# Bucketed attention with a mixture of experts: another order of the attention units among the projection jobs

## What was changed

The plan of a turn is written anew. In chunks 1 to 3 the values of the previous chunk's last unit come behind the first two v jobs instead of at the end of their own chunk, and the output projection comes in two halves, apart from each other; each half waits only for the units of its own sequence. "To keys" of a chunk's last unit stands among the kr jobs. In chunk 3 the sort matrix is cut into three steps ("shift", "exp", "scale"), and its feats, logits, k and q jobs are dealt out differently; the last turn, which has no jobs, gets its output projection in halves too. The hooks of the layer norm move to other steps. No instruction's work or shape changes.

```diff
--- before.py
+++ after.py
@@ -93,62 +93,74 @@
 
 
 
-NEXT_AFTER = {("softmax", 0): [("next norm", "stats")], ("softmax", 8): [("next norm", 0)], ("values", 8): [("next norm", 1)],
+NEXT_AFTER = {("softmax", 0): [("next norm", "stats")], ("softmax", 8): [("next norm", 0)], ("softmax", 9): [("next norm", 1)],
               ("softmax", 10): [("next bias",)]}
 NORM_AFTER = {("softmax", 1): [("ffn norm", "x1")], ("values", 1): [("ffn root", 0)], ("softmax", 3): [("ffn norm", "scale y")],
-              ("values", 3): [("ffn norm", "y")], ("softmax", 4): [("ffn base",)], ("values", 4): [("ffn norm", "of y")],
-              ("values", 5): [("ffn root", 1)], ("softmax", 7): [("ffn norm", "scale rows")],
-              ("values", 6): [("ffn norm", "rows")], ("values", 7): [("at", 0), ("at", 1)], ("values", 8): [("gates",), ("gating", "shift")],
-              ("to keys", 10): [("gating", "exp")],
+              ("softmax", 4): [("ffn norm", "y"), ("ffn base",)], ("softmax", 5): [("ffn norm", "of y")], ("values", 5): [("ffn root", 1)],
+              ("softmax", 6): [("ffn norm", "scale rows")],
+              ("softmax", 7): [("ffn norm", "rows")], ("values", 7): [("at", 0), ("at", 1)],
+              ("values", 8): [("gates",), ("gating", "shift")], ("to keys", 9): [("gating", "exp")],
               ("softmax", 11): [("gating", "choose")], ("values", 11): [("prefix",), ("gating", "locate")],
               ("softmax", 13): [("gating", "slots")], ("softmax", 14): [("dispatch", 0, 4)],
               ("softmax", 15): [("dispatch", 4, 8)]}
 
 
-def plan(chunks, following):
...
+def units(c):
+
+    return [{kind: (kind, 4 * c + k) for kind in ("scores", "softmax", "to keys", "values")} for k in range(4)]
+
+
+def chunk_for_sorted(c, last_of_inputs):
+
+    u0, u1, u2, u3 = units(c)
+    nxt = c + 1
+    v, k, kn, vr, q, kr = ([(name, nxt, n) for n in range(4)] for name in ("v", "k", "kn", "vr", "q", "kr"))
+    steps = [u0["scores"], v[0], v[1], u0["softmax"]]
+    if c:
+        steps += [("values", 4 * c - 1), v[2], v[3], ("out", c - 1, 0), u1["scores"], k[0], k[1], u1["softmax"], u0["to keys"],
+                  ("out", c - 1, 1), k[2], k[3], u2["scores"], u0["values"], u1["to keys"], u2["softmax"], ("rt", nxt),
+                  kn[0], kn[1], vr[0], vr[1], u3["scores"], u1["values"], u2["to keys"], u3["softmax"]]
+    else:
+        steps += [v[2], v[3], u1["scores"], k[0], k[1], u1["softmax"], u0["to keys"], k[2], k[3], ("rt", nxt), u2["scores"],
+                  u0["values"], kn[0], kn[1], u1["to keys"], u2["softmax"], vr[0], vr[1], u3["scores"], u1["values"],
+                  u2["to keys"], u3["softmax"]]
+    steps += [kn[2], kn[3], vr[2], vr[3], q[0], q[1], u2["values"], q[2], q[3]]
+    if last_of_inputs:
+        steps += [("xt", 0), ("xt", 1)]
+    steps += kr[0:2] + [u3["to keys"]] + kr[2:4]
+    if last_of_inputs:
+        steps.append(("next x",))
+    return steps
+
+
+def chunk_for_next_turn():
+
+    c = CHUNKS - 1
+    u0, u1, u2, u3 = units(c)
+    v, k, q = ([(name, 0, n) for n in range(4)] for name in ("v", "k", "q"))
+    feats, logits = [("feats", g) for g in range(3)], [("logits", g) for g in range(2)]
+    return [u0["scores"], v[0], v[1], u0["softmax"], ("values", 4 * c - 1), v[2], v[3], ("out", c - 1, 0), u1["scores"],
+            feats[0], feats[1], u1["softmax"], u0["to keys"], ("out", c - 1, 1), feats[2], k[0], u2["scores"], u0["values"],
+            logits[0], logits[1], u1["to keys"], u2["softmax"], ("R", "shift"), k[1], k[2], u3["scores"], u1["values"],
+            ("R", "exp"), u2["to keys"], u3["softmax"], ("R", "scale"), k[3], q[0], u2["values"], q[1], q[2], u3["to keys"], ("out", c, 0), q[3],
+            u3["values"], ("out", c, 1)]
+
+
+def last_chunk():
+
+    c = CHUNKS - 1
+    u0, u1, u2, u3 = units(c)
+    return [u0["scores"], ("values", 4 * c - 1), ("out", c - 1, 0), u0["softmax"], u1["scores"], ("out", c - 1, 1), u0["to keys"],
+            u1["softmax"], u2["scores"], u0["values"], u1["to keys"], u2["softmax"], u3["scores"], u1["values"],
+            u2["to keys"], u3["softmax"], u2["values"], ("out", c, 0), u3["to keys"], u3["values"], ("out", c, 1)]
+
+
+def plan(following):
 
     steps = []
-    for c in chunks:
...
+    for c in range(CHUNKS - 1):
+        steps += chunk_for_sorted(c, following and c == CHUNKS - 2)
+    steps += chunk_for_next_turn() if following else last_chunk()
     ahead = NEXT_AFTER if following else {}
     return [s for step in steps for s in [step] + ahead.get(step, []) + NORM_AFTER.get(step, [])]
 
@@ -157,7 +169,7 @@
 
     four = range(4)
     return ([("v", 0, n) for n in four] + [("feats", g) for g in range(3)] + [("k", 0, n) for n in four] +
-            [("logits", 0), ("logits", 1), ("R",)] + [("q", 0, n) for n in four])
+            [("logits", 0), ("logits", 1), ("R", "shift"), ("R", "exp"), ("R", "scale")] + [("q", 0, n) for n in four])
 
 
 class Banks:
@@ -437,7 +449,7 @@
         return cols.rearrange("p (t r) -> p t r", r=ROW)[:, :, 0:D]
 
 
-    FIRST, TURN, LAST = first_plan(), plan(range(CHUNKS), True), plan(range(CHUNKS), False)
+    FIRST, TURN, LAST = first_plan(), plan(True), plan(False)
     before_first = {"full": 0, "act": 0, "dve": 0}
     before_turns = Banks(FIRST, before_first).total()
     per_turn = Banks(TURN, before_first).count
@@ -708,7 +720,7 @@
                         act.wait_ge(mixed_loaded, it * 768 + 768)
                     g = step[1]
                     empty(step, feats_t[:, g * 512:g * 512 + 512], bank(banks, step))
-                elif kind == "R":
+                elif step == ("R", "exp"):
                     emptied(act, banks, ("logits", 1))
                     nc.scalar.activation(r_exp[:, :], r_exp[:, :], ACT.Exp).then_inc(r_exped, 1)
                 elif kind == "v":
@@ -813,7 +825,7 @@
                 ins.then_inc(r_link, 1)
                 dve.wait_ge(r_link, it * R_LINKS + (R_LINKS + k + 1))
 
-            def sort_matrix():
+            def shifted_logits():
 
                 lw = [bank(banks, ("logits", g))[:, 0:(b - a) * 64].rearrange("p (h v) -> p h v", v=BUCKETS)
                       for g, (a, b) in enumerate(hs)]
@@ -826,6 +838,9 @@
                     nc.vector.scalar_tensor_tensor(
                         r_exp[:, a * 64:b * 64].rearrange("p (h v) -> p h v", v=BUCKETS), lw[g], 0.0,
                         view(rstat, 0, P, a, [[1, b - a], [0, BUCKETS]]), ALU.max, ALU.subtract).then_inc(work_dve, 1)
+
+            def sort_matrix():
+
                 dve.wait_ge(r_exped, it + 2)
                 re3 = r_exp[:, :].rearrange("p (h v) -> p h v", v=BUCKETS)
                 rlink(2, nc.vector.tensor_reduce(rsum, re3, AX_X, ALU.add))
@@ -955,7 +970,9 @@
                     nc.vector.memset(live[:, :], 1.0)
 
             for step in steps:
-                if step[0] == "R":
+                if step == ("R", "shift"):
+                    shifted_logits()
+                elif step == ("R", "scale"):
                     sort_matrix()
                 elif step[0] == "gating" and step[1] != "exp":
                     gating(step[1])
@@ -1191,8 +1208,7 @@
                     last.then_inc(work_full, 1)
                 elif kind == "out":
                     c, n = step[1:]
-                    if n == 0:
-                        pe.wait_ge(o_done, it * UNITS + (4 * c + 4))
+                    pe.wait_ge(o_done, it * UNITS + (4 * c + 3 + n))
                     w = free_bank(step)
                     for t in range(4):
                         for pp in range(2):
```

More of the change, by code:

```diff
@@ L105 @@
               ("softmax", 15): [("dispatch", 4, 8)]}
-def plan(chunks, following):
-    def four(name, c):
-        return [(name, c, n) for n in range(4)]
-    steps = []
-    for c in chunks:
[L117 to L151, removed]
```

## The computation

```python
q = _merge_heads(x @ w_q, h)
k, v = jnp.split(x @ w_kv, 2, axis=-1)
...
blk = _look_around(_bucketed(lk.reshape(B1, t, dh), buckets), -1.0)
dots = jnp.einsum('bnie,bnje->bnij', blq, blk)
...
local_out = jnp.einsum('bnij,bnje->bnie', attn, blv).reshape(b, lh, t, dh)
...
feats = jnp.concatenate([bq.sum(2), bk.sum(2)], axis=-1)
R = jax.nn.relu(jnp.einsum('bud,bdv->buv', feats, W))
R = jax.nn.softmax(R, axis=-1)
bk_r = jnp.einsum('buv,bvtd->butd', R, bk)
bv_r = jnp.einsum('buv,bvtd->butd', R, bv)
bk2 = jnp.concatenate([bk_r, bk], axis=2)
bv2 = jnp.concatenate([bv_r, bv], axis=2)
dots2 = jnp.einsum('buie,buje->buij', bq, bk2) * dh ** (-0.5)
attn2 = jax.nn.softmax(dots2, axis=-1)
sink_out = jnp.einsum('buij,buje->buie', attn2, bv2).reshape(b, sh, t, dh)
...
return out @ w_out + b_out
```

## The kernel as it stood

| | |
|---|---|
| time, median of 3 runs | 843.4 us (842.02 to 846.7) |
| profiled execution: time, span | 847.01 us, 845.3 us |
| TensorE busy | 745.0 us, 88% of the span |
| VectorE, ScalarE, GpSimd busy | 461.6, 425.9, 217.2 us |
| second turn, 214 to 380 us: TensorE, VectorE, ScalarE busy | 150.34, 102.70, 90.61 of 166 us |
| TensorE's waits of transposes for p_wide of GpSimd | 23.4 us in 23 waits |
| TensorE's granted clock over the span | 0.952 of full speed |

### One profiled run, no edit

How to read it: one execution, slowest core, us unless ns; L and a number is a source line. 1 busy time by engine, 2 the same in 40 slices (tenths; PEclk the granted TensorE clock), 3 DMA queues, 4 the chain that set the end, 5 groups by cost and what they waited for, 6 DMA issues and landing times. The chain is left out here.

```text
span 845.3 us, 20356 instructions
## 1 busy us (share of the span) xinstructions
PE 745.0 (88%) x7894; PEld 564.5 (67%) x7894; DVE 461.6 (55%) x1233; ACT 425.9 (50%) x711; POOL 217.2 (26%) x229
## 2 busy tenths in 40 slices
PE   0889999997889999869899998899999869979993
PEld 0666777785667777747677777667677755756663
DVE  1266766664767556637666566376655825521214
ACT  0457474635466645445675454474846216524430
POOL 9501211215113112151131211512211240213451
PEclk9989999999999989999999899999999968989997
DMA  7282304321222132302221324022233113032317
GB/s 221 40 242 62 65 22 102 62 57 33 49 50 57 41 87 51 62 28 53 51 52 51 76 51 87 28 51 55 48 79 71 29 47 133 13 121 77 108 48 211
DMA packets 65593, 60.66 MB, mean 72 GB/s; under 512 B 7863, under 2 KB 59741, under 8 KB 65373
## 3 DMA queue, kind: packets, MB, share of 16 engines
q1 hardware_dynamic: 63196, 54.57, 26.6%
q0 software_dynamic: 2304, 4.81, 1.6%
HBM read 15.82 MB, written 13.25 MB: 34 GB/s over the span
## 5 line engine op out<-in xcount | busy, mean ns | idle before, releaser
L474 POOL TENSOR_TENSOR p_wide<-probs,mask_sort 128x384 f32<-128x384 f32 x48 | 77.0, 1604 | 373.5 <-DVE probs L882 373.4
L1077 PEld LDWEIGHTS ps_o<-p_t,vals 128*64 128x64 f32 (+1 forms) x2048 | 68.7, 143 | 41.1 <-ACT p_t L760 32.2
L1058 PEld LDWEIGHTS ps_e<-ident,p_wide 128*128 128x128 f32 (+1 forms) x512 | 59.6, 143 | 50.3 <-POOL p_wide L474 41.9
L1058 PE MATMUL ps_e<-ident,p_wide 128*128 128x128 f32 (+1 forms) x512 | 72.1, 286 | 23.9 <-POOL p_wide L474 23.4
L1077 PE MATMUL ps_o<-p_t,vals 128*64 128x64 f32 (+1 forms) x2048 | 76.5, 230 | 11.3 <-ACT p_t L760 5.7
L760 ACT COPY p_t<-ps_e 128x1024 f32<-128x1024 f32 (+1 forms) x64 | 64.7, 1011 | 34.2 <-PE ps_e L1058 33.4
L1151 PE MATMUL work<-xn_cur,w_qkv 128*128 128x512 f32 x160 | 80.7, 621 | 0.8 <-DVE r_exp L826 0.5
L737 ACT COPY q_diag<-work 64x512 f32<-64x512 f32 x128 | 74.2, 580 | 4.8 <-PE work L1151 3.2
L1392 ACT ACTIVATE h_t<-ps_h,cols 128x512 f32<-128x512 f32 x64 | 43.9, 687 | 57.6 <-PE ps_h L1548 57.5
L681 ACT COPY v_nat<-work 128x512 f32<-128x512 f32 x64 | 37.4, 586 | 64.5 <-PE work L1143 64.5
L767 ACT COPY att_t<-ps_o 128x512 f32<-128x512 f32 x64 | 37.7, 589 | 63.7 <-PE ps_o L1077 63.2
(11 more groups left out here) (257 smaller groups left out, 1335.4 us busy)
## 6 DMA issues: line engine op xcount, KB each, us to landing
vals<-v_nat SPq DMA_DIRECT2D x192, 64.0 KB
vals<-v_re SPq DMA_DIRECT2D x192, 64.0 KB
vals<-v_nat SPq DMA_DIRECT2D x48, 80.0 KB
disp<-keys SPq DMA_DIRECT2D x1, 2112.0 KB, 8.8
xe_all<-disp SPq DMA_DIRECT2D x8, 264.0 KB, 4.7
x_sb<-in_x_dram SPq DMA_DIRECT2D x4, 512.0 KB, 7.4
moe<-keys SPq DMA_DIRECT2D x1, 2048.0 KB, 14.9
at<-a_cols SPq DMA_DIRECT2D x4, 512.0 KB, 2.7
```

What stands on the lines that cost most here:

```text
L474: return engine.tensor_tensor(p_wide[:, g0 * n:g1 * n].rearrange("p (a m b) -> p a m b", m=shape[1], b=shape[2]), view(probs, 0, P, g0 * k ...
L1058: last = nc.tensor.transpose(ps_e[0:n, g * P:g * P + P], p_wide[:, g * n:g * n + n], ident[:, :])
L1077: last = nc.tensor.matmul(ps_o[64 * j:64 * j + 64, g * 64:g * 64 + 64], vals[c % 2][0:n, o:o + 64], p[:, j], start=True, stop=True)
```

## Forecast, written ahead of the run

TensorE was taken to set the pace, its waits being what an order can change. Gaining 2.2 us in each of three looped turns and about 0.5 us in the last makes 7 us: 836 us, range 826 to 845.

## Timing with the edit

Change in run time: +6.3%.

The changed kernel takes 893.23 us (median of 4 runs, 890.09 to 901.56) against 842.71 us before: a ratio of 1.063, 95% interval 1.057 to 1.069. It is about 50 us slower, where about 7 us faster was forecast.

A forecast was written before the change was run, and what follows sets the result against it.

The forecast's parts named there:

- The new order's gain in chunk 3: Chunk 3 of each looped turn: of 6.0 us of TensorE waits behind the sort matrix, about 1.5 us stay.
- The late columns: Chunk 2, values of unit 8: normalised columns come some 4 us later, costing about 1.6 us more a turn.
- with TensorE's clock unchanged: Whole kernel: TensorE's clock stays as it was, and on that condition the gain is 7 us.
- The bare kr copies: Three chunk ends a turn: VectorE's copy of last kr job lies bare about 0.9 us each, 2.7 us a turn.
- The sum: Each of three looped turns: 6.5 - 2.7 - 1.6 = 2.2 us gained; last turn about 0.5 us.
- The way to the other side: Bare kr copies and later columns cost half as much again, chunk 3 waits stay: 849 us; slower had chance 0.12.

## Review

### Why the prediction was wrong

The main cause: at three places the new list puts a step so that an in-order queue stands in front of work that is ready (the first step of the sort matrix behind a softmax, the store of the normalised columns ahead of the mixed values, a rescaling ahead of its square root), and TensorE waits 45.8 us for what comes late there (6.2 us before), with half-clock matmuls behind some of the waits. Putting the three right, and leaving all the rest of the new order, brought the time from 893.2 to 842.1 us, 1.001 of the kernel before (0.997 to 1.005). Of the 45.8 us 14.1 then still stand, 13.6 of them for ScalarE to empty the banks of k_nat.

**The new order's gain in chunk 3 was right in kind, and one of its steps spoiled it.** The prediction saw 6.0 us of waits in chunk 3 of a turn and left 1.5 of them standing, since the sort matrix was now cut in pieces. The timelines of VectorE, ScalarE and TensorE in the changed kernel, in order of time, show what it did not look at:

```profile
374.93 2.89 PE L1151 MATMUL work<-sort_w,v_re 128*128 128x64 f32 x24
377.66 1.04 PE L1075 MATMUL ps_e<-ident,p_wide 128*128 128x128 f32 x8
...
378.74 1.01 ACT L772 COPY p_t<-ps_e 128x1024 f32<-128x1024 f32 x1 [3.05 <-PE ps_e L1075]
379.65 0.31 ACT L766 ACTIVATE shifted<-shifted 128x128 f32<-128x128 f32 x1
...
379.99 0.29 DVE L891 TENSOR_REDUCE stat<-shifted 128x8 f32<-128x128 f32 x1 [3.82 <-ACT shifted L766]
...
381.62 0.68 DVE L833 TENSOR_REDUCE rstat<-work 128x8 f32<-128x512 f32 x1
...
382.94 1.02 DVE L838 SCALAR_TENSOR_TENSOR r_exp<-work,rstat 128x512 f32<-128x512 f32 x2
...
383.69 2.07 PE L1168 MATMUL work<-xn_cur,w_qkv 128*128 128x512 f32 x2 [4.13 <-DVE r_exp L838]
```

The logits are done at 377.8 us, and VectorE is idle. But in its queue the softmax of unit 14 stands ahead of the step that empties the banks of the logits, that softmax waits for ScalarE's exponential, and the exponential waits in ScalarE's queue behind a copy of unit 13. So VectorE starts that step at 381.62 us, 3.8 us behind the logits, and with three banks in the ring TensorE's next k job waits 4.13 us. With that step moved right behind the logits the kernel took 879.9 us, 13 us less. With the three places put right, chunk 3 of the second turn went from 47.2 to 41.3 us between the first scores of one chunk and the next; this is the gain the prediction had seen (4.5 us a turn), at a granted clock of 1.00 in both, and although the values of unit 11, 1.15 us, now lie in this chunk.

**The late columns were seen and mis-sized.** The prediction said that the normalised columns come some 4 us later, and with them the mixed values of chunk 2 that are sent behind their store, and put 1.6 us a turn on it. They do come 4.0 us later. The wait went from 1.24 to 3.70 us in the second turn, 2.5 more, and from 5.7 to 15.0 us in all four turns. The larger part of the error is the next step, "with TensorE's clock unchanged": behind the 3.70 us wait the granted clock fell from 1.00 to 0.51 for 9.6 us. With the store moved behind the mixed values the kernel took 867.0 us, 26 us less, of which 15.0 are waits and 15.7 are matmul time, less some 5 us that grew elsewhere. The term was forecast at 6 us over four turns. The late values are what delays the columns: with only these put back at the end of their chunk, hooks and store as in the change, the kernel took 858.6 us, 35 us less than the changed one, and the wait for the values of unit 8 was 2.9 us in all instead of 15.0.

The Trainium skill, page "TensorE: Matmul & The Clock Gate", section "Part 1: The HAM clock gate", says that the array's clock gate has a throttled and a full state, and that how busy the array has lately been decides between them. The trace agrees: 1.00 through the wait, 0.51 behind it.

**The hooks were not costed at all.** The prediction went through the units and jobs of the list, not through the norm steps that hang on it. In chunk 1 VectorE's rescaling was hung behind softmax 6, while the square root that it needs stayed behind the values of unit 5, which the new list has after the scores of unit 7. VectorE, then ScalarE and TensorE in the changed kernel:

```profile
290.78 0.20 DVE L74 RECIPROCAL ln_small<-ln_small 128x8 f32<-128x8 f32 x1 [5.03 <-ACT ln_small L700]
...
291.92 0.69 DVE L874 TENSOR_TENSOR s_masked<-ps_s,mask_quad 128x512 f32<-128x512 f32 x1
...
289.25 1.28 ACT L700 ACT_TABLE_LOAD   x1
290.54 0.21 ACT L700 ACTIVATE ln_small<-ln_small 128x8 f32<-128x8 f32 x1
...
294.01 0.31 ACT L766 ACTIVATE shifted<-shifted 128x128 f32<-128x128 f32 x1 [1.06 <-DVE shifted L883]
294.22 1.05 ACT L693 COPY k_nat<-work 128x512 f32<-128x512 f32 x2
...
294.84 1.13 PE L1194 MATMUL work<-v_nat,r_t 128*128 128x512 f32 x2 [3.49 <-ACT k_nat L693]
```

VectorE stands for 5.03 us for the root although the scores of unit 7, written from 286.51 to 287.66 us, lie ready; it masks them at 291.92. ScalarE's exponential comes at 294.01, and the copies of k_nat behind it free the bank that TensorE has waited 3.49 us for. With the rescaling behind softmax 7 the kernel took 884.9 us, 8 us less, though one of its four runs, 893.6, lies among those of the changed kernel (890.1 to 901.6). The wait in chunk 1 was then still 2.44 us; two table loads of 1.28 us, for the square root and back, stand ahead of the same copies in ScalarE's queue, and what they alone cost was not measured.

The Trainium skill, page "TensorE: Matmul & The Clock Gate", section "Architectural detail: the array is 16× 32×32, not 1× 128×128", says that ScalarE and VectorE take their queues strictly first in, first out. The trace agrees: VectorE stood 5.03 us with the scores ready.

**The bare kr copies were right.** With the last unit's values gone from the end of a chunk, VectorE's copy of the last kr job has nothing running over it. About 0.9 us at each of three chunk ends was forecast; the traces show 0.79 to 0.84 at all twelve. With the values of the last unit put back to the end of their chunk, on top of the three repairs, the kernel took 831.6 us against 842.1, and 0.986 of the kernel before: 10 us, where 0.9 times twelve makes 11. That these agree so well is in part luck: in the two traces 9.6 us of waits for these copies went and 2.7 us of a wait ahead of the next layer, while 5.0 us more stood for ScalarE's copies (k_nat, r_t) and for p_wide.

**The sum.** The prediction had a gain of 6.5 us a turn less 4.3 us (2.7 for the kr copies, 1.6 for the late columns). With the three places put right, the second turn of the profiled execution takes 164.2 us against 166.0: 5.9 us gained in chunk 3 and 1.3 in chunk 2, 1.7 lost in chunk 0 and 3.9 in chunk 1, where vr jobs wait for ScalarE's copies. So the gain in chunk 3 is given back in good part in the chunks ahead of it, and in the median the repaired kernel and the kernel before are the same (842.1 and 841.6 us); the two traces are of executions that took 839.9 and 847.0 us, so that the turn's 1.7 us is more than the medians show. Over the whole span the waits for p_wide fell from 23.4 to 9.3 us and those for the values of unit 8 from 5.7 to none; against them stand 13.6 us for k_nat, 5.2 for r_t and 9.6 for the kr copies, none of which the kernel before has. Of these three the prediction had priced the kr copies alone.

The way to the other side that the prediction named, with the bare kr copies and the late columns half as dear again and the waits of chunk 3 kept, had the right place in chunk 3 and the right second place, the late columns, but neither the clock nor the hook. Its 849 us is also not what its terms make: 2.0 us gained less 6.45 lost in each of three turns is 13.4 us on 843.4, about 857 us, the last turn left out.

### What to carry to other kernels

When a list sets the order for all engines, a new order has to be read once for each queue: for every step, what stands ahead of it in its own queue, and what that waits for. The steps that cost here were a hook, a store in a DMA queue, which the late values held up, and a bank-freeing step behind a softmax; a step that frees a shared buffer belongs ahead of any step that can wait. Price a wait of several us of a busy TensorE with what the clock does behind it: here 15.7 us of slower matmuls went with 15.0 us of waits when the store was moved, but only 1.6 us (760.9 less 759.3) with the 12.3 us of waits for the banks of the logits, so the price differs from place to place.

### What the runs showed of the hardware that was not expected

The clock does not follow the length of a wait alone. In the changed kernel the same wait of 3.49 us in chunk 1 was followed by matmuls at half pace in the first turn (four of 128x512 in 3.62 us against 1.88) and not in the second (1.88 us). In the kernel before, the 1.24 us wait of the second turn was followed by 9 us at a mean granted clock of 0.62 (304.5 to 313.5 us: 1.00 in the first 1.1 us, 0.56 in the 7.8 us behind them), so a short wait is no safeguard; why it fell there stays open.

The releaser that the profile names for a wait on two transfers can be the wrong one of the two: it gave vals<-v_nat for a wait that vanished when vals<-v_re was no longer queued behind a store.
